# Half-height score products in the attention steps, coarse queries and keys summed on GpSimd, and another order of the first batch

## What was changed

It has three parts.

In the steps, `scores_k` multiplies only the 64 rows of its head group, and so do the row maxima beside the steps (`beside`, n >= 32). The causal mask is then added in two products of 64 rows, with two halves of an identity. The order of the row maxima alternates between the head groups, and the values have 12 columns for each head instead of 32.

```diff
-TURN = (0, 3, 1, 2)
+TURN = ((0, 3, 1, 2), (3, 0, 2, 1))
+def place_of(i):
+    r, k = i % R, i // R
+    return r, k // T, TURN[r][k % T]
...
-        v_aug = sb("v_aug", [P, T, H, 32])
+        v_aug = sb("v_aug", [P, T, H, 12])
...
+                rows = slice(SLOT * r, SLOT * r + SLOT) if beside else slice(0, P)
+                pe.matmul(psum[:, k, 0:(t + 1) * P], qs[rows, C * r + c, t * P:(t + 1) * P],
+                          ks[rows, c, 0:(t + 1) * P], start=True, stop=True)
+                if not beside:
+                    ...
+                    return
+                for half in range(2):
+                    n = t * P + SLOT * half
+                    ins = pe.matmul(psum[:, k, n:(t + 1) * P], ident_h[rows, half, :],
+                                    hidden_h[rows, 0, half, SLOT * half:P], start=False, stop=(half == 1),
+                                    skip_group_check=True)
...
                 for r in range(R):
-                    pe.matmul(psum[:, k + r, 0:N - kb * P], ks[:, c, kb * P:(kb + 1) * P],
-                              qs[:, C * r + c, kb * P:N], start=True, stop=True)
-                for r in range(R):
-                    ins = pe.matmul(psum[:, k + r, 0:P], ident_b[:, :], hidden[:, 1, :], start=False, stop=True,
-                                    skip_group_check=True)
+                    rows = slice(SLOT * r, SLOT * r + SLOT)
+                    pe.matmul(psum[:, k + r, 0:N - kb * P], ks[rows, c, kb * P:(kb + 1) * P],
+                              qs[rows, C * r + c, kb * P:N], start=True, stop=True)
+                for half in range(2):
+                    n = SLOT * (half + 1)
+                    for r in range(R):
+                        rows = slice(SLOT * r, SLOT * r + SLOT)
+                        ins = pe.matmul(psum[:, k + r, 0:n], ident_h[rows, half, :], hidden_h[rows, 1, half, 0:n],
+                                        start=False, stop=(half == 1), skip_group_check=True)
```

```diff
-    own = [("hqk", g, cc, side, 1) for cc in range(2) for side in range(2)]
...
-    return (values[:1] + own, values[1:] + ahead[:1], ahead[1:])[r]
+    return (values[:2], values[2:] + ahead[:2], ahead[2:])[r]
...
+                def pair_sums(g, side):
+                    for cc in range(2):
+                        pool.wait_ge(*drain(b, "hqk", g, cc, side))
+                    ...
+                    for level in range(1, LEVELS + 1):
+                        ...
+                        pool.tensor_tensor(to, pair[:, :, :, 0], pair[:, :, :, 1], ALU.add)\
+                            .then_inc(pairs_done[0], 1)
+                        src, width = to, width // 2
...
                 for u in range(UNITS):
                     ...
+                    if u % 3 < 2:
+                        pair_sums(u // 3, u % 3)
...
-                    if tp != 1:
-                        pe.wait_ge(*drain(b, "hqk", g, 1, 1, 0 if tp == 0 else 1))
+                    if tp == 0:
+                        pe.wait_ge(*drain(b, "hqk", g, 1, 1))
+                    elif tp == 2:
+                        pe.wait_ge(*nth(pairs_done, b, PAIR_STEPS * (g + 1)))
...
+                        for i in range(2):
+                            ins = dve.scalar_tensor_tensor(
+                                out=to[:, :, 64 * i:64 * i + 64], in0=psum[:, k:k + R, 64 * i:64 * i + 64],
+                                scalar=w["levels"][:, i:i + 1],
```

```diff
+NORM = ["eps", "neg_half", "ident"]
+FIRST = ["qk0", "v0", "gate", "up", "rope0", "o0", "down", "bo"]
+REST = [k for k in RESIDENT if k not in NORM + FIRST]
...
-            sp.wait_ge(in_first[0], 16 * len(FIRST))
-            for name in REST:
-                sp.dma_start(w[name][:], dram[name]).then_inc(in_rest[0], 16)
...
+                if not moe:
+                    for name in REST:
+                        act.dma_start(w[name][:], dram[name]).then_inc(in_rest[0], 16)
...
                     stats0(after)
                     norm0(after)
+                    weights()
```

More of the change, by code:

```diff
@@ L30 @@
+import itertools
 from contextlib import ExitStack
@@ L124, in pieces_at, with level_at, coarse_keys @@
     g, r = u // 3, u % 3
-    own = [("hqk", g, cc, side, 1) for cc in range(2) for side in range(2)]
     ahead = projections(g + 1) if g + 1 < G else []
     values = [("hv", g, tp) for tp in range(XT // 2)]
-    return (values[:1] + own, values[1:] + ahead[:1], ahead[1:])[r]
+    return (values[:2], values[2:] + ahead[:2], ahead[2:])[r]
 def projections(g):
-    return [("hqk", g, cc, side, 0) for cc in range(2) for side in range(2)]
+    return [("hqk", g, cc, side) for cc in range(2) for side in range(2)]
+def level_at(level):
+    return (N, N + N // 2, N + N // 2 + N // 4 + N // 16, N + N // 2 + N // 4)[level - 1]
+def coarse_keys(x, t, q):
+    at, level = (2 * q, 1) if t == T else (2 * q, 2) if q < 2 else (0, q + 1)
+    n0 = level_at(level) + 2 * BLOCK * at
+    if level == LEVELS:
+        return x[:, n0:n0 + 2 * BLOCK]
+    return x[:, n0:n0 + 4 * BLOCK].rearrange("p (k two i) -> p k two i", two=2, i=BLOCK)[:, :, 0, :]
 def in_turn(pieces, steps):
@@ L470, in build @@
         cT = xnT
-        coarse = sb("coarse", [P, 3, 2 * P])
-        qT = [sb("qT", [P, 2, XT * P])]
-        kT = [sb("kT", [P, 2, XT * P])]
+        coarse = sb("coarse", [P, 2 * P])
+        qT = [sb("qT", [P, 2, WIDTH + 2 * P])]
+        kT = [sb("kT", [P, 2, WIDTH])]
         v_h = sb("v_h", [P, 2, XT, GH * HDH])
@@ L490, in build @@
         h1T = o_sb
[L492 to L496, removed]
+        qT.append(probs[:, :, :, :].rearrange("p a r n -> p (a r n)")[:, 0:2 * (WIDTH + 2 * P)]            .rearrange("p (two n) -> p two n", two=2))
+        kT.append(rot[:, :, :].rearrange("p a n -> p (a n)")[:, 0:2 * WIDTH].rearrange(
+            "p (two n) -> p two n", two=2))
         sums = probs[:, 0, 0, 0:480]
@@ L715, in _ @@
             pool.memset(v_aug[:, :, :, :], 1.0).then_inc(setup_pool[0], 1)
[L716 to L719 removed]
+            pool.memset(hidden[:, :], 0.0).then_inc(setup_pool[0], 1)
+            pool.memset(hidden_h[:, :, :, :], 0.0).then_inc(setup_pool[0], 1)
+            pool.memset(ident_h[:, :, :], 0.0).then_inc(setup_pool[0], 1)
             pool.wait_ge(setup_pool[0], 5)
[L721 to L723 removed]
+            pool.affine_select(out=hidden[:, :], in_=hidden[:, :], compare_op=ALU.is_ge, fill=NEG,
+                               base=0, pattern=[[-1, P]], channel_multiplier=1).then_inc(setup_pool[0], 1)
+            for k, (r, (by, sign)) in enumerate(itertools.product(range(R), enumerate((-1, 1)))):
+                to = hidden_h[SLOT * r:SLOT * r + SLOT, by, :, :]
+                pool.wait_ge(setup_pool[0], 6 + k)
+                pool.affine_select(out=to, in_=to, compare_op=ALU.is_ge, fill=NEG, base=0,
+                                   pattern=[[-sign * SLOT, 2], [sign, P]], channel_multiplier=-sign)\
                     .then_inc(setup_pool[0], 1)
[L725 removed]
+            pool.wait_ge(in_norm[0], 16 * len(NORM))
+            pool.wait_ge(setup_pool[0], SETUP_POOL - 2)
             def inverse_root(b, i, done, k, src, eps):
@@ L768, in head @@
                     half = width // 2
[L769 to L774, removed]
+                    pool.tensor_copy(coarse[:, to:to + half].rearrange("p (k i) -> p k i", i=BLOCK),
+                                     halves[:, :, 0, :]).then_inc(coarse_done[0], 1)
                     at, to = at + width, to + half
@@ L783, in rest @@
                     .then_inc(base_done[0], 1)
+                def pair_sums(g, side):
+                    for cc in range(2):
+                        pool.wait_ge(*drain(b, "hqk", g, cc, side))
+                    x = (qT, kT)[side][g % 2]
+                    src, width = x[:, :, 0:N], N // 2
+                    for level in range(1, LEVELS + 1):
+                        pair = src.rearrange("p c (n two) -> p c n two", two=2)
+                        to = x[:, :, level_at(level):level_at(level) + width]
+                        if level > 1:
+                            pool.wait_ge(*nth(pairs_done, b, PAIR_STEPS * g + 2 * LEVELS * side + level - 1))
+                        pool.tensor_tensor(to, pair[:, :, :, 0], pair[:, :, :, 1], ALU.add)\
+                            .then_inc(pairs_done[0], 1)
+                        src, width = to, width // 2
+                    if side == 1:
+                        return
+                    pool.wait_ge(*nth(pairs_done, b, PAIR_STEPS * g + LEVELS))
+                    at = WIDTH
+                    for level in range(1, LEVELS + 1):
+                        half = max(N >> level + 1, 2 * BLOCK)
+                        n0 = level_at(level)
+                        odd = x[:, :, n0:n0 + 2 * half].rearrange(
+                            "p c (k two i) -> p c k two i", two=2, i=BLOCK)[:, :, :, 1, :] if level < LEVELS else \
+                            x[:, :, n0 + BLOCK:n0 + 3 * BLOCK]
+                        to = x[:, :, at:at + half]
```

(73 more changed lines are left out.)

57 lines of the change are left out of this document (31 added, 26 removed).

## The program it belongs to

```python
# x: (4, 512, 128); for each of the 4 batches:
# layer 0: attention (16 heads of 8, rope, causal) and a SiLU-gated ffn (384)
q, k = rope(x @ Wq.T), rope(x @ Wk.T)
attn = softmax(q @ k.T * SCALE + causal_mask)
x = x + (attn @ v) @ Wo.T + bo + ffn(x)            # on normed x
# layer 1a: hierarchical attention, 16 heads of 64
q, k, v = split(x @ w_qkv.T)
for _ in range(4):                                  # coarser levels
    q = q.reshape(..., -1, 2, 64).mean(2)
    k = k.reshape(..., -1, 2, 64).mean(2)
    v = v.reshape(..., -1, 2, 64).sum(2)
# level 0: blocks of 16 on the diagonal, causal; level > 0: the odd block's queries
# on the even block's keys; y = exp(S - max) @ v, A = its row sums
out = (sum of y, repeated 2**level) / (sum of A + 1e-8) @ w_out.T + b_out
# layer 1b: causal attention (16 heads of 4, rope) from a latent of 64, then a
# mixture of 8 experts (256 wide), the best 2 of each token
```

## Where the time went without the edit

| | |
|---|---|
| median of 3 runs (lowest, highest) | 1025.08 us (1024.88, 1026.16) |
| profiled execution: its own time; its span | 1026.91 us; 1025.0 us |
| granted TensorE clock, mean | 0.975 |
| TensorE busy | 911.8 us (89%) |
| VectorE busy | 550.9 us (54%) |
| ScalarE busy | 486.9 us (48%) |
| GpSimd busy | 92.3 us (9%) |
| chain of waits, by engine | PE 72%, DVE 12%, ACT 8%, issue 4%, DMA 1% |

### One profiled run, no edit

How to read it: one execution, slowest core, us unless ns; L and a number is a source line. 1 busy time by engine, 2 the same in 40 slices (tenths; PEclk the granted TensorE clock), 3 DMA queues, 4 the chain that set the end, 5 groups by cost and what they waited for, 6 DMA issues and landing times.

```text
span 1025.0 us, 22897 instructions
## 1 busy us (share of the span) xinstructions
PE 911.8 (89%) x9381; PEld 561.6 (55%) x9496; DVE 550.9 (54%) x1517; ACT 486.9 (48%) x906; POOL 92.3 (9%) x167
## 2 busy tenths in 40 slices
PE   4488799899989999999999989999998989989797
PEld 2145366565554656656554656656454556656554
DVE  5472335665684535673686434664667253565243
ACT  1145277553236377643426457654414547655221
POOL 4000310000000211000000210100000031000000
PEclk9699699999999999999999999999999999999799
DMA  8300010001300020000400020000310011000000
GB/s 282 111 2 18 11 33 2 3 2 19 46 2 1 2 70 2 3 2 3 63 1 2 1 51 21 3 2 2 45 19 3 2 35 26 2 3 2 1 0 11
DMA packets 22743, 23.30 MB, mean 23 GB/s; under 512 B 5232, under 2 KB 21488, under 8 KB 22128
## 3 DMA queue, kind: packets, MB, share of 16 engines
q1 hardware_dynamic: 20192, 19.40, 8.2%
q10 hardware_dynamic: 2448, 2.43, 0.8%
HBM read 9.24 MB, written 1.05 MB: 10 GB/s over the span
## 4 chain that ended last, share of the span: by engine, by line
PE 72%; DVE 12%; ACT 8%; issue 4%; DMA 1%; ACTq 1%; POOL 1%; SPq 0%; DVEq 0%; POOLq 0%
PE psum L1568 10%; PE psum L1478 8%; PE psum L1714 6%; PE psum L1444 6%; DVE maxima L1189 5%; PE psum L1463 5%; PE psum L1774 4%; PE psum L1581 4%; PE psum L1720 4%; PE psum L1740 3%; PE psum L1517 3%; PE psum L1447 2%; PE psum L1466 2%; DVE wide L1287 2%; PE psum L1487 2%
## 5 line engine op out<-in xcount | busy, mean ns | idle before, releaser
L1189 DVE TENSOR_REDUCE maxima<-psum 128x1 f32<-128x128 f32 (+3 forms) x512 | 229.8, 484 | 111.5 <-PE psum L1447 110.3
L855 ACT ACTIVATE probs<-psum 128x1024 f32<-128x1024 f32 (+3 forms) x256 | 174.3, 705 | 166.1 <-PE psum L1466 166.1
L1444 PE MATMUL psum<-ks,qs 128*128 128x128 bf16 (+3 forms) x469 | 131.3, 301 | 26.6 <-DMA ks<-parts 11.2
L1568 PE MATMUL psum<-hT,w_w 128*128 128x512 f32 x256 | 125.4, 614 | 3.8 <-DVE wide L1287 3.4
L1447 PE MATMUL psum<-hidden,ident_b 128*128 128x128 bf16 x512 | 108.9, 221 | 8.4 <-DVE maxima L1189 6.5
L1463 PE MATMUL psum<-qs,ks 128*128 128x256 bf16 (+3 forms) x488 | 105.4, 297 | 9.7 <-DVE maxima L1189 3.6
L1444 PEld LDWEIGHTS psum<-ks,qs 128*128 128x128 bf16 x512 | 49.5, 98 | 111.0 <-DVE maxima L1189 73.2
L1478 PE MATMUL psum<-probs,v_aug 128*32 128x512 f32 (+3 forms) x1024 | 95.2, 444 | 0.0
L1011 ACT ACTIVATE a_bd<-sT 32x256 f32<-32x256 f32 x192 | 78.7, 410 | 2.5
L1581 PEld LDWEIGHTS psum<-w_w,wide 128*128 128x128 f32 x512 | 64.2, 192 | 23.7 <-issue 19.0
L1581 PE MATMUL psum<-w_w,wide 128*128 128x128 f32 x512 | 69.4, 279 | 3.5 <-issue 3.5
(11 more groups left out here) (148 smaller groups left out, 1208.1 us busy)
## 6 DMA issues: line engine op xcount, KB each, us to landing
w_w<-in_w SPq DMA_DIRECT2D x3, 1024.0 KB, 8.5
qs<-parts SPq DMA_DIRECT2D x48, 64.0 KB
ks<-parts SPq DMA_DIRECT2D x36, 64.0 KB
w_qkv<-in_qkv SPq DMA_DIRECT2D x1, 1536.0 KB, 6.9
qs<-parts SPq DMA_DIRECT2D x48, 32.0 KB
ks<-parts SPq DMA_DIRECT2D x48, 32.0 KB
x_sb<-in_x SPq DMA_DIRECT2D x4, 256.0 KB, 3.0
qs<-m_hi SPq DMA_DIRECT2D x64, 2.0 KB
```

Of the source, the lines that this page charges most:

```text
L855: act.activation(probs[:, n % P_RING, :, 0:width], psum[:, k:k + R, 0:width], ACT.Exp, scale=(1.0 / HD0, 1.0 / HD1 ** 0.5)[a])\
L1189: dve.tensor_reduce(maxima[:, g % 2, at:at + 1], s, AX.X, ALU.max)\
L1444: pe.matmul(psum[:, k, 0:(t + 1) * P], qs[:, C * r + c, t * P:(t + 1) * P], ks[:, c, 0:(t + 1) * P], start=True, stop=True)
L1568: ins = pe.matmul(psum[:, k + i, :], w[("w1", "w3")[i]][:, e, fc * P:(fc + 1) * P], hT[:, :], start=True, stop=True)
```

## Expected

The prediction took TensorE to bound the kernel wherever the change acts. From 1025 us it subtracted 34 us (coarse queries and keys), 20 us (steps) and 8 us (start), giving 963 us, range 940 to 988 us.

## Timing with the edit

The edit hardly moved the run time (-0.29%).

The changed kernel takes 1024.45 us (median of 20 executions, 1016.27 to 1026.11); the kernel before took 1027.24 us beside it (20 executions, 1023.84 to 1030.23). The ratio is 0.9971, 95% interval 0.9957 to 0.9985: about 3 us faster, where 62 us had been forecast.

The account below looks back on a forecast made before the run.

Parts of the forecast that it names:

- TensorE bounds the hierarchical stage: Hierarchical stage: TensorE taken as the limit, busy 61.68 of 66 us, where ScalarE has 46.01 us.
- the coarse projections are worth about 34 us: Hierarchical stage: coarse projections leave TensorE (43.2 us in four batches), their evictions leave ScalarE; 34 us counted as gain.
- GpSimd's sums fit into a unit: Hierarchical stage: four levels of one side estimated at 2.5 us on GpSimd, within a unit of 5.5 us.
- hold the third unit for up to 1 us: Hierarchical stage: key sums come behind a unit's maximum and may delay a group's third unit by up to 1 us.
- halves run side by side: Attention steps: a pair's two half-height score products overlap, about 0.15 us less per step at mean width 320 columns.
- the steps gain 20 us: Attention steps: 256 steps give at most 38 us; 20 us counted because VectorE and ScalarE limits are near.
- the start gains 8 us: Kernel start: earlier norm and late weights no longer sharing DMA engines with the first stack; 8 us counted.
- the wait of 11.2 us: Kernel start: TensorE's wait for the first stack, which shared the DMA engines with the late weights.
- The path named for the other side: Steps and hierarchical stage: halves don't overlap, TensorE waits 4 us in each of 16 groups; 1066 us; slower given 0.04.

## Afterwards

### Why the prediction was wrong

The forecast was 963 us (940 to 988) for a kernel that took 1024.45 us against 1027.24 us before, ratio 0.9971 (0.9957 to 0.9985). The main cause of the small gain is the place of the new sums in GpSimd's order. Between the first unit's maximum and the third unit of each group of heads GpSimd works 7.3 us without a gap, and the third unit starts 0.2 us behind its last sum. With the sums left out (and the coarse levels not computed) the kernel took 991.8 us; with the same sums each put one unit earlier it took 999.7 us. So this order alone costs 24.8 us and the sums altogether 32.6 us, the clock that goes with them included (22 and 30 us by the ratios to before). By the stages' times 27 of the missing 61 us lie in the hierarchical stage, 17 in the steps and 17 at the start.

- **That TensorE bounds the hierarchical stage and that the coarse projections are worth about 34 us.** This held: with the sums left out the stage took 75 us instead of 85 us in each batch, 40 us in all. With the sums as they are it took 83.1 to 83.6 us, so 7 us in four batches were left.
- **That GpSimd's sums fit into a unit and hold the third unit for up to 1 us.** This is the step that failed. The cost of one side was right (2.5 us estimated, 2.5 to 2.6 us measured). Failed was the comparison with a unit of 5.5 us, the mean of before. The change takes the projections out of the first unit, which shrinks from about 5.0 us to between 2.6 and 3.1 us, while GpSimd must do two subtractions, two sets of sums and the copies in a row: 7.3 us. From first to third unit it takes 9.2 to 9.5 us, and GpSimd with the 1.8 us to the first maximum ahead of it accounts for all of that. TensorE's direct waits for the sums are only 21.1 us. The rest shows in longer units behind (from the first group's third unit to the next 6.1 to 7.5 us instead of 4.8 to 4.9 us without the sums) and in the clock (0.96 over the later stages instead of 1.00).
- **That halves run side by side and the steps gain 20 us.** The mechanism held: two products of 384 columns take 0.34 us instead of 0.50 us, and a first attention at full clock fell from 32.3 to 30.3 us, 0.7 us of that from the new order of the maxima and the narrower values. The size did not hold: the steps with all their edits gained 3.0 us by the stages' times, and with full-height products put back the kernel took 1025.35 us, so half height is worth 0.9 us. In the first steps of the second attention the granted clock falls in every batch with half height (0.57 to 0.72 over those stretches, that is, much of them at 1.2 instead of 2.4 GHz) and in one batch of four with full height, and the first group takes about 11.0 us instead of 10.2 us. Ahead of the fall TensorE was less busy with half height: 65% of the first 3.7 us of these steps, against 74% with full height and 85% before; in the first attention, where no fall follows, it was 84%. The clock was no term of the forecast. The Trainium skill, TensorE: Matmul & The Clock Gate, The HAM clock gate, says that a monitor sets the clock by how busy the array has been; these shares agree with it. Whether the idle time or the half height itself brings the falls was not tested.
- **That the start gains 8 us.** It lost 9.0 us, up to the first latent product. The first projections behind the norm did come 1.9 us earlier (13.8 instead of 15.7 us). The late weights moved behind the stack did not speed it up: it landed at 48.6 us instead of 42.1 us. With the weights put ahead of it again the kernel took 1015.19 us, 9.3 us less; with the weights held back until it had landed, 1019.76 us. Against the weights ahead of it, the first product with the values comes 7.1 us later: 4.1 us by the stack and 3.0 us by the maxima's rows, which land in 4.7 us instead of 1.7 us with the weights beside them. Of the stack's 4.1 us, 2.5 us go when the weights wait for it. The other 1.6 us stand beside the rate of its 1 KB rows, 44 to 80 GB/s alone and 116 to 167 GB/s behind the weights. The forecast read the wait of 11.2 us as contention and did not ask how long the stack takes without it. In the later batches of the kernel before it runs at the slow rate too, hidden behind the experts.
- **The path named for the other side**, no overlap of the halves and 4 us of waiting for GpSimd per group, did not come: there was overlap, and the wait was 1.3 us per group directly; with all that follows from it, the sums cost 32.6 us in 16 groups, 2 us each.

The clock runs through all three. Over the 20 executions of the changed kernel the time goes with its mean granted clock, from 1016.27 us at 0.953 to 1026.11 us at 0.942, correlation -0.97, 6.9 us for 0.01. The mean clock fell from 0.975 to 0.940; at that slope, drawn on beyond the range it was read in, this is an estimated 24 us. It overlaps with the amounts above (the kernels without sums and with early sums are both at 0.957), so it is not to be added to them. And the mean clock alone does not set the time: with full-height products it was 0.958 and the kernel still took 1025.35 us.

What stays open: whether idle time or half height makes the clock fall in the second attention's first steps; why a row packet alone is slower than one behind the weights (a second queue is not the reason: before, one queue nearly alone moved 121 to 158 rows in a microsecond at 39 to 41 us, while two at once moved 64 to 66 at 32 to 35 us with the weights held back); and how much of the 32.6 us is the wait itself and how much its clock. No run separates the last two.

### What to carry to other kernels

When work moves to an idle engine, don't hold its duration against the old interval between its deadlines: the same change shortens that interval. Lay out the receiving engine's whole order between the last input and the deadline, and put the work as early as its inputs allow. And for a transfer that waits behind others, find how long it takes alone (here in a later batch of the same trace) before counting the queue ahead of it as a loss. Where an engine's own work gets shorter beside engines that stay as they were, look at its idle time and its granted clock before counting the whole saving.

### What the runs showed of the hardware

- Row transfers from SBUF to SBUF in packets of 1 KB ran at 44 to 80 GB/s alone and at 116 to 167 GB/s in the 12 us behind a burst of weights at 390 to 437 GB/s. In the trace's records the mean packet took 124 ns alone (24 to 27 us, changed kernel) and 57 ns behind the weights (31 to 42 us, weights ahead of the stack).
- With products of half height TensorE's clock fell to its lower level in the first steps of the second attention in four batches of four, with full height in one of four. In the first 3.7 us of these steps TensorE was busy 65% of the time with half height and 74% with full height.
- GpSimd adds neighbouring pairs of fp32 in 1.01 us for 512 results per partition, 0.62 us for 256, 0.41 us for 128 and 0.29 us for 64.
